# Layer 1's edge pass of a graph network, run backwards with its queries read in edge order

## The diff under test

`edges0` also stores its finished rows in edge order into a new table `x1_edges`, one plain 256 KB store for each group. `edges1` walks the groups, and the edges in them, from the last to the first. The target rows come from `x1_edges` by a plain load. Such a row is complete only at the last edge of a run, so a mask (1 there, 0 elsewhere) is multiplied into its scale and shift, and a scan along the reversed run carries q on. Maximum, denominator and numerator are carried by reversed scans, and the scatter takes place at the first edge of a run. The indices come by small loads from memory instead of copies on GpSimd. The rectification moves to ScalarE, the product of weights and values to GpSimd; the moments are taken by `bn_aggr`, the biases of k and v join the edge weights as a 17th row, and the two exponents come from one difference. Row buffers have four slots, and every stage has its own lag, up to 7 instead of 5.

```diff
+            v.scalar_tensor_tensor(out=cols[:, 7, :], in0=same[:, :], scalar=float(NOWHERE), in1=dst_f[:, :],
+                                   op0=ALU.mult, op1=ALU.max).then_inc(s_cols, 1)
+            v.tensor_copy(coef[:, 3, 0:GROUP - 1], same[:, 1:GROUP])
+            chain(v.tensor_copy(coef[:, 3, GROUP - 1:GROUP], same_next[:, :]))
+            v.tensor_scalar(cols[:, 8, :], coef[:, 3, :], -1.0, 1.0, ALU.mult, ALU.add)
...
+            def put_rows(g, slot, turn):
+                two = slot % 2
+                sp.wait_ge(s_out, g + 1)
+                sp.sem_inc(s_go, 1)
+                sp.dma_start(dram["x1_edges"][bass.ds(g, 1), :, :].rearrange("o p c -> (o p) c"), fold(outrow[:, two, :, :])).then_inc(s_put[two], 16)
...
+            skewed(sp, GE, (load_sources, 0), (load_targets, 1), (load_runs, 2), (load_ends, 4), (put_rows, 6), width=4)
...
+            def load_targets(g, slot, turn):
+                if after(g, 4):
+                    sp.wait_ge(s_rect, g - 3)
+                    sp.sem_inc(s_go, 1)
+                sp.dma_start(rows[:, slot, TILES:K, :].rearrange("p k c -> p (k c)"),
+                             dram["x1_edges"][bass.ds(GE - 1 - g, 1), :, :].rearrange("o p c -> (o p) c")).then_inc(s_dst[slot], 16)
...
+            skewed(sp, GE, (load_sources, 0), (load_targets, 0), (load_mask, 1), (load_attr, 2), (load_runs, 3), (load_ends, 6), width=4)
...
-                pool.tensor_copy(gidx[:, slot, :].rearrange("p (k o) -> p k o", o=1), index_of(keep, GE, (0, 2), g)).then_inc(s_gidx, 1)
...
-                for k in range(K):
-                    pool.indirect_dma_start(rows[:, slot, k, :], None, dram["x1"], bass.IndirectOffsetOnAxis(ap=gidx[:, slot, k:k + 1], axis=0)).then_inc(s_rows[slot], 16)
...
+                for k in range(TILES):
+                    pool.indirect_dma_start(rows[:, slot, k, :], None, dram["x1"], bass.IndirectOffsetOnAxis(ap=src_i[:, slot, k:k + 1], axis=0)).then_inc(s_rows[slot], 16)
...
+            def weigh(g, slot, turn):
+                two = slot % 2
+                pool.wait_ge(s_prob, g + 1)
+                pool.wait_ge(s_vT, g + 1)
+                if after(g, 2):
+                    pool.wait_ge(s_scan, g - 1)
+                pool.tensor_tensor(pv[:, two, :], prob[:, two, :], vT[:, two, :], ALU.mult).then_inc(s_pv, 1)
+
+            def shifts(g, slot, turn):
+                two = slot % 2
+                pool.wait_ge(s_spread, g + 1)
                 if after(g, 2):
                     pool.wait_ge(s_norm, g - 1)
-                pool.tensor_tensor(factor[:, slot, :], spreads[:, slot, :], half[:, :], ALU.pow).then_inc(s_factor, 1)
+                pool.tensor_tensor(factor[:, two, :], spread2[:, two, :], half[:, :], ALU.pow).then_inc(s_factor, 1)
                 pool.wait_ge(s_factor, g + 1)
-                pool.tensor_tensor(shift[:, slot, :], lessmean2[:, slot, :], factor[:, slot, :], ALU.mult).then_inc(s_shift, 1)
+                pool.wait_ge(s_mask[slot], 16 * (turn + 1))
+                if after(g, 2):
+                    pool.wait_ge(s_norm, g - 1)
+                pool.tensor_tensor(factor[:, two, TILES:K], factor[:, two, TILES:K], mask[:, slot, :], ALU.mult).then_inc(s_masked, 1)
+                pool.wait_ge(s_masked, g + 1)
+                pool.tensor_tensor(shift[:, two, :], lessmean2[:, two, :], factor[:, two, :], ALU.mult).then_inc(s_shift, 1)
...
+            skewed(pool, GE, (gather, 0), (weigh, 5), (shifts, 3), (scatter, 7), width=4)
...
+            def rectify(g, slot, turn):
+                two = slot % 2
+                act.wait_ge(s_mean, g + 1)
+                if after(g, 2):
+                    act.wait_ge(s_norm, g - 1)
+                for k in range(K):
+                    last = act.activation(rectified[:, two, k, :], rows[:, slot, k, :], ACT.Relu, bias=minus[:, two, k:k + 1])
+                last.then_inc(s_rect, 1)
...
+                act.wait_ge(s_diff, g + 1)
+                if after(g, 1):
+                    act.wait_ge(s_prob, g)
+                    act.wait_ge(s_fade, g)
+                act.activation(clamp[:, 0, :], diff[:, two, :], ACT.Relu, scale=-1.0).then_inc(s_clamp, 1)
+                act.activation(clamp[:, 1, :], diff[:, two, :], ACT.Relu).then_inc(s_clamp, 1)
+                if after(g, 2):
+                    act.wait_ge(s_scan, g - 1)
+                act.wait_ge(s_clamp, 2 * g + 1)
+                act.activation(prob[:, two, :], clamp[:, 0, :], ACT.Exp, scale=-1.0).then_inc(s_prob, 1)
+                act.wait_ge(s_clamp, 2 * g + 2)
+                act.activation(fade[:, two, :], clamp[:, 1, :], ACT.Exp, scale=-1.0).then_inc(s_fade, 1)
...
+            skewed(act, GE, (exponents, 5), (rectify, 2), (normalise, 3), (values, 4), (columns, 3), width=4)
...
+            def row_moments(g, slot, turn):
...
+                for k in range(K):
+                    last = v.bn_aggr(moment1[:, two, k, :], stats1[:, two, k, :])
+                last.then_inc(s_moment1, 1)
...
+            def queries(g, slot, turn):
+                two = slot % 2
+                v.wait_ge(s_q, g + 1)
+                v.wait_ge(s_runs[slot], 16 * (turn + 1))
+                if after(g, 2):
+                    v.wait_ge(s_qk, g - 1)
+                v.tensor_tensor_scan(query[:, two, ::-1], runs[:, slot, 1, ::-1], p_q[:, ::-1],
+                                     0.0 if isinstance(g, int) and g == 0 else query[:, 1 - two, 0:1], ALU.mult, ALU.add).then_inc(s_query, 1)
...
+                v.tensor_tensor_scan(top[:, two, GROUP - 1::-1], p_score[:, ::-1], runs[:, slot, 0, ::-1],
+                                     -HUGE if first else top[:, 1 - two, 0:1], ALU.max, ALU.add).then_inc(s_top, 1)
...
+                v.tensor_tensor(diff[:, two, :], p_score[:, :], top[:, two, 1:GROUP + 1], ALU.subtract).then_inc(s_diff, 1)
...
+                v.tensor_tensor_scan(denom[:, two, ::-1], fade[:, two, ::-1], prob[:, two, ::-1], carry(denom), ALU.mult, ALU.add)
                 v.wait_ge(s_pv, g + 1)
-                v.tensor_tensor_scan(numer[:, slot, :], fade2[:, slot, :], pv[:, :], carry(numer), ALU.mult, ALU.add).then_inc(s_scan, 1)
...
+            skewed(v, GE, (finish, 7), (accumulate, 6), (rectified_stats, 3), (queries, 4), (rectified_moments, 3), (score, 4), (spreads, 3),
+                   (row_stats, 1), (running_top, 4), (row_moments, 1), (differences, 4), (row_means, 1), (denominators, 6), width=4)
...
-                    last = v.tensor_scalar(rectified[:, slot, k, :], rows[:, slot, k, :], mean[:, k:k + 1], 0.0, ALU.subtract, ALU.max)
...
-                v.tensor_tensor(fade[:, :], top[:, slot, 0:GROUP], barrier[:, slot, :], ALU.add).then_inc(s_fade, 1)
-                v.tensor_tensor(prob[:, slot, :], p_score[:, :], top[:, slot, 1:GROUP + 1], ALU.subtract)
-                v.wait_ge(s_fade, 2 * g + 1)
-                v.tensor_tensor(fade2[:, slot, :], fade[:, :], top[:, slot, 1:GROUP + 1], ALU.subtract).then_inc(s_fade, 1)
...
-            skewed(v, GE, (first_norms, 1), (running_top, 3), (accumulate, 4), (finish, 5), (score, 2), width=4)
...
+                pe.matmul(p_q[:, :], weight[:, 2, :], xT[:, two, 1, :], start=True, stop=True).then_inc(s_q, 1)
+                for i, bank, signal in ((0, p_k, s_k), (1, p_v, s_v)):
+                    pe.matmul(bank[:, :], weight[:, i, :], xT[:, two, 0, :], start=True, stop=False)
+                    for j in range(TILES):
+                        last = pe.matmul(bank[:, j * P:(j + 1) * P], w_edge[:, i, j, :], attrT[:, two, :], start=False, stop=(j == TILES - 1))
+                    last.then_inc(signal, 1)
...
-            skewed(pe, GE, (scores, 3), (turn_back, 5), (turns, 2), (project, 2), peel=2, width=4)
...
+            skewed(pe, GE, (project, 4), (scores, 4), (turn_back, 6), (turns, 3), width=4)
```

More of the change, by code:

```diff
@@ L280, in _ @@
                 v.tensor_copy(parts[:, i, :], turned[i][:, :]).then_inc(s_taken, 1)
+            for i in range(4):
+                v.wait_ge(s_turned, i + 3)
+                v.tensor_copy(record_i[:, :, i, :], turned[(2 + i) % 5][:, :].rearrange("p (j g) -> p g j", g=GE)).then_inc(s_taken, 1)
             for i in range(3):
[L282 to L287, removed]
+                v.wait_ge(s_turned, i + 7)
+                last = v.tensor_copy(record_f[:, :, i, :], turned[1 + i][:, :].rearrange("p (j g) -> p g j", g=GE))
             last.then_inc(s_record, 1)
@@ L323, in _ @@
             pe.wait_ge(s_cols, 1)
[L324 removed]
+            for at, kind in enumerate((3, 4, 0, 1, 2, 7, 5, 6, 8)):
                 if at >= 5:
@@ L578, in finish @@
                     act.wait_ge(s_scatter[two], 64 * turn)
+                    act.wait_ge(s_put[two], 16 * turn)
                 act.activation(outrow[:, two, :, :], p_out[:, :, :], ACT.Copy).then_inc(s_out, 1)
@@ L1048, in edges1 @@
     K = 2 * TILES
+    EK = TILES * EDGE_C
+    full = E // GROUP
+    assert GE - full == 1
```

(134 more changed lines are left out.)

268 lines of the change are left out of this document (135 added, 133 removed).

## The computation

```python
h = jnp.maximum(_layernorm(x), 0.0)             # x is layer 0's output
xn = _layer_norm(h, ln1_g, ln1_b)
q, k, v = xn @ Wq + bq, xn @ Wk + bk, xn @ Wv + bv      # 4 heads of 32
e = edge_attr @ We
kj, vj = k[src] + e, v[src] + e
alpha = jnp.sum(q[dst] * kj, axis=-1) / np.sqrt(32)
m = jax.ops.segment_max(alpha, dst)
p = jnp.exp(alpha - m[dst])
denom = jax.ops.segment_sum(p, dst)
out = jax.ops.segment_sum(p / denom[dst] * vj, dst)
# then skip, gate, layer norm and MLP for each node
```

## Baseline

| | |
|---|---|
| median of 3 runs | 7256.99 us (7256.88 to 7261.82) |
| profiled execution, its own time | 7254.17 us |
| span of its profile | 7252.9 us |
| busy in the span | PE 5805.9, PEld 4249.5, DVE 6117.7, ACT 3450.5, POOL 5014.8 us |
| gathers of `edges1`, first and last start | 3019.9 and 4894.6 us |
| 3200 to 4800 us (inside `edges1`), busy | PE 1134.10, DVE 1197.80, ACT 602.89, POOL 1184.18 us |
| the same stretch, granted TensorE clock | 0.61 |
| 330 to 2900 us, granted TensorE clock | 0.96 |

### Profiler output for the unedited kernel

The page is one execution under the profiler, slowest core; times in us unless marked ns, Lnnn a source line. Parts: engine busy times, 40 slices in busy tenths (PEclk is TensorE's granted clock), DMA queues, the critical chain, the costliest instruction groups (busy, mean ns, idle before and its releaser), DMA issues. The chain is left out here.

```text
span 7252.9 us, 138804 instructions
## 1 busy us (share of the span) xinstructions
PE 5805.9 (80%) x33864; PEld 4249.5 (59%) x33864; DVE 6117.7 (84%) x19726; ACT 3450.5 (48%) x8144; POOL 5014.8 (69%) x5696
## 2 busy tenths in 40 slices
PE   7788888877777777677776776774999999999999
PEld 3577777766666666444443443443666666666666
DVE  8899999978888888677777777777999999999997
ACT  0367777743333333233333333333555555555555
POOL 0388888877777777667777777774666666666665
PEclk9899999999999999765656656666999999999999
DMA  7266666643333333211111111111222222222221
GB/s 296 92 208 212 211 210 210 211 130 84 88 90 91 91 93 93 69 43 46 50 50 50 53 52 51 53 53 44 71 70 70 70 70 70 70 70 70 69 69 59
DMA packets 613250, 698.83 MB, mean 96 GB/s; under 512 B 181023, under 2 KB 384966, under 8 KB 609354
## 3 DMA queue, kind: packets, MB, share of 16 engines
q1 hardware_dynamic: 531402, 531.56, 22.8%
q0 software_dynamic: 81536, 164.42, 8.0%
HBM read 349.94 MB, written 361.29 MB: 98 GB/s over the span
## 5 line engine op out<-in xcount | busy, mean ns | idle before, releaser
L1157 POOL DMA_INDIRECT e_rows<-x,e_gidx x784 | 788.8, 1006 | 295.5 <-issue 210.7
L609 DVE TENSOR_TENSOR e_prod<-e_wide,e_ps_aggs 128x2048 f32<-128x2048 f32 x392 | 878.0, 2282 | 30.3 <-ACT e_ps_aggs L566 29.8
L655 PE MATMUL e_ps_sum<-ident,e_prod 128*128 128x128 f32 x6272 | 784.2, 280 | 109.8 <-DVE e_prod L609 86.8
L1786 PEld LDWEIGHTS n_ps_y<-n_w,n_hidden 128*128 128x128 f32 x6272 | 790.5, 194 | 133.0 <-issue 95.6
L1786 PE MATMUL n_ps_y<-n_w,n_hidden 128*128 128x128 f32 x6272 | 856.8, 284 | 0.0
L1515 POOL TENSOR_TENSOR n_scales<-n_spreads,n_half 128x8 f32<-128x8 f32 x196 | 320.6, 1636 | 749.7 <-DVE n_spreads L1683 749.7
L655 PEld LDWEIGHTS e_ps_sum<-ident,e_prod 128*128 128x128 f32 x6272 | 708.4, 144 | 174.2 <-DVE e_prod L609 173.7
L1781 PE MATMUL n_ps_hid<-n_x3T,n_w 128*128 128x512 f32 x1568 | 809.0, 619 | 0.2 <-ACT n_x3T L1569 0.2
L1587 ACT ACTIVATE n_normed<-n_rectified,n_shift,n_scales 128x128 f32<-128x128 f32 x784 | 322.9, 482 | 543.7 <-POOL n_shift L1517 543.7
L1575 ACT ACTIVATE n_hidden<-n_ps_hid,n_b 128x512 f32<-128x512 f32 x784 | 515.1, 677 | 88.7 <-PE n_ps_hid L1781 82.5
L1178 POOL DMA_INDIRECT attended<-e_outrow,e_sidx x392 | 395.0, 1008 | 206.8 <-issue 90.8
(11 more groups left out here) (276 smaller groups left out, 16719.7 us busy)
## 6 DMA issues: line engine op xcount, KB each, us to landing
attended<-pre_zeros SPq DMA_DIRECT2D x28, 1792.0 KB, 43.2
bases<-n_bases SPq DMA_DIRECT2D x196, 256.0 KB, 2.7
wide<-n_softmax SPq DMA_DIRECT2D x196, 256.0 KB, 3.0
x<-n_x SPq DMA_DIRECT2D x196, 256.0 KB, 2.9
wide<-n_x SPq DMA_DIRECT2D x196, 256.0 KB, 3.0
n_rows<-x SPq DMA_DIRECT2D x196, 256.0 KB, 2.6
n_attended<-attended SPq DMA_DIRECT2D x196, 256.0 KB, 3.0
n_rows<-in_x SPq DMA_DIRECT2D x195, 256.0 KB, 2.8
```

Source lines behind the costliest of these rows:

```text
L609: v.tensor_tensor(prod[:, j, :, :].rearrange("p k (h d) -> p k h d", h=HEADS0), wide[:, slot, j, 0:HM].rearrange("p (h k o) -> p k h o", k ...
L655: last = pe.matmul(tile, prod[:, j, k, :], ident[:, :], start=False, stop=(k == MIX - 1), is_transpose=True)
L1157: pool.indirect_dma_start(rows[:, slot, k, :], None, dram["x1"], bass.IndirectOffsetOnAxis(ap=gidx[:, slot, k:k + 1], axis=0)).then_inc(s_ ...
L1786: last = pe.matmul(p_y[slot % 2][:, j, :], hidden[:, k, j * P:(j + 1) * P], w2[:, k, :], start=False, stop=(k == CH - 1 and j == TILES - 1))
```

## On the chip

Run time went down by 6.2%.

The changed kernel takes 6806.92 us (median of 4 runs, 6802.66 to 6812.8) against 7258.11 us before (7256.88 to 7261.82). The ratio is 0.9378 with a 95% interval of 0.9362 to 0.9394: 451 us faster. The profiled execution took 6802.66 us, its span is 6801.4 us.

What follows compares the result with a forecast made beforehand. GpSimd was taken to bound layer 1's edge pass before, the circle through TensorE at a mixed clock after: 98 x (19.3 - 15.4) = 382 us less, plus about 20 and 15 us, gives 347 us less, 6910 us, range 6790 to 7050.

Steps and rivals of the forecast that it cites:

- GpSimd's transfers bounded the edge pass: Layer 1's edge pass: GpSimd has no slack in a 19.3 us group; four gathers fewer take 5.1 us off it.
- How the new loop is bound: Layer 1's edge pass after the change: TensorE's mixed clock sets 15.4 us a group; no other engine reaches 14 us.
- the sum: Whole kernel: 98 x (19.3 - 15.4) = 382 us less, about 20 and 15 us added back, 347 us less, 6910 us.
- the circle through TensorE: Layer 1's edge pass, spreads through score: about 13.5 us at the fast clock, 17.3 at the slow, 15.4 expected mixed.
- The terms for engines: Layer 1's edge pass, busy per group: GpSimd about 13.9 us, VectorE 12.5 to 13.5, ScalarE about 10.5.
- Filling, draining and the store: Two more stages of lag add about 20 us; the extra 256 KB store per group in layer 0's edge pass about 15.
- The way it could have been slower: Layer 1's edge pass: backward scans at twice 1.3 us, 20.2 us a group, about 7370 us; any slower ending had chance 0.05.
- the silent one: Stages outside the diff, such as layer 1's node pass: no term in the forecast, so implicitly zero change.
- the slack given to GpSimd: Layer 1's edge pass: GpSimd at about 13.9 us in a 15.4 us group, so 1.5 us of slack.

## Looking back

### Why the prediction was right, and what it did not see

The forecast was 6910 us with a range of 6790 to 7050 us; 6806.92 us lies inside, near its lower end. The cause of most of the gain was forecast rightly: GpSimd's transfers bounded the edge pass, and four fewer free it. How the new loop is bound was half right, and one part of the outcome was not in the sum at all. That the total came near is in part luck: without 100 us that nobody forecast the kernel would have taken about 6907 us, and the smaller misses cancel.

**The main cause.** Of the 451 us, 399 us come from layer 1's edge pass, where a group of 512 edges went from 19.24 to 14.97 us. GpSimd's stream of indirect transfers had been the bound: eight gathers and four scatters of about 1.3 us each, pauses included; from 3400 to 4400 us of the trace before, no wait of GpSimd for another engine is listed. Putting the four gathers by target back into the otherwise changed kernel gave 7250.77 us, a group of 19.48 us. Putting one plain load of the same size in their place in the otherwise unchanged kernel gave 6964.84 us, a group of 16.40 us. So the four ways of combining the parts read:

| a group of `edges1`, us | eight gathers | four gathers |
|---|---|---|
| old order, scans and engines | 19.24 | 16.40 |
| new order, scans and engines | 19.48 | 14.97 |

The removal of the gathers is necessary for all of the edge pass's gain. The rest (four slots, new lags, rectification on ScalarE, fewer operations on VectorE) gains nothing while GpSimd is the bound and 1.43 us a group once it is not. It doesn't relieve GpSimd itself: the index copies go (2.2 us with their waits), but the product and the mask come, and GpSimd's busy time for a group with eight gathers is 15.4 us with the rest and 14.2 us without. VectorE's busy time for a group went from 14.5 us, with the gathers alone removed, to 11.8 us (710.03 of 900 us, of 14.97). How the 1.43 us divide between lighter VectorE and new lags was not tried.

**The bound of the new loop.** The prediction took GpSimd at about 13.9 us and said that the circle through TensorE, at a clock that stays mixed, would set about 15.4 us; the circle is normalise, turn, project, score, and the next group's spreads behind it on VectorE. So it gave GpSimd 1.5 us of slack, and that is wrong: in the changed kernel GpSimd waits for other engines only 22.1 of 900 us, 0.4 us a group. Nearly all of it is for the spreads (52 groups of 59), so the circle does end last, but only just. Two runs bear on this. With the product moved from GpSimd (1.28 us less there) to VectorE (0.68 us more there) a group was 14.76 us, only 0.2 us less, and GpSimd waited 1.3 us of it. With the small edge matmuls left out as well it was 13.64 us, and GpSimd waited only 3.8 of 900 us; with the product's 1.28 us on top, an estimate, that would be 14.9 us. GpSimd and the circle are level in the changed kernel. Whether a shorter circle alone would have helped it was not tried. The granted clock was 0.71 from 3300 to 4200 us where it had been 0.60 in the same stretch before; that may be why the circle came out below the 15.4 us, which no run separates. With 14.97 for 15.4 and 19.24 for 19.3, 97 groups make 414 us where the sum had 382.

**The terms for engines.** GpSimd was put too low: it needs about 14.6 of the 14.97 us. The prediction's own terms (19.3 less 5.1 and 2.2, plus 1.1 and 0.2) make 13.3 us and not the 13.9 it gave. The product took 1.28 us, not 1.1, the scatters 1.10 us on average, not 1.01, and the pauses before the scatters 0.46 us each, not 0.30. VectorE was put at 12.5 to 13.5 us, where its terms make 11.4 to 13.0, and is busy 11.8; ScalarE at 10.5 and is busy 9.1 (545.40 of 900 us, of 14.97), with 2.43 us for eight rectifications. VectorE and ScalarE did not decide.

**Filling, draining and the store.** Two more stages of lag were put at 20 us of filling and draining. That (the stage less 97 groups) grew from 69 to 84 us; the longer setup before the first gather, 16.5 us more, had no term: 32 us in all. The extra store of 256 KB a group in layer 0's edge pass was put at 15 us; the stage grew by 1.5 us, as it hides behind work that was there.

**What the sum lacked.** The node pass of layer 1, in which nothing was changed, became 100 us shorter; the pass of layer 0 up to its edge stage 25 us longer. Both were implicitly zero. The first is explained. The change left VectorE's loop of the node pass 65 instructions further on in its stream. In the kernel before, that loop stopped for about 3 us once in each turn (137.4 us over 45 turns), and 237 packets of instructions were fetched during the pass, against 14 after. With 65 one-element memsets put ahead of that loop in the kernel before, and nothing else, the kernel took 7154.15 us instead of 7255.46, and the packets fell to 13. The eight kernels of this study divide without exception: four have 237 to 239 packets in this pass, and their row loads span 2178 to 2199 us; four have 13 to 15 packets, and their row loads span 2094 to 2102 us.

The Trainium skill, "Runtime: NRT & Kernel Launch", section "Instruction fetch mechanics", states that an engine holds two blocks of 16 KiB, 256 instructions each, and that a taken branch to a block outside them has to wait for a fetch. The loop in question is 293 instructions long as built, so by that rule its place decides whether it touches two blocks or three. The traces agree that the place decides: same loop, other place, no packets and no gap. Which places are bad comes out otherwise than a count of blocks has it, and here the measurement decides. Counted in the programs as built, the loop begins at instruction 2601, 2606 or 2740 of VectorE's stream in the four kernels with the gap and at 2664, 2666 or 2700 in the four without. Only 36 neighbouring places of each 256 make 293 instructions touch three blocks, and 2601 and 2740 cannot both be among them. That stays open.

The 25 us in the first passes are not explained. All five kernels with the changed first stage show 24 to 33 us there, the three with the old one at most 2.5 us; there are no extra instruction packets (8 against 9 in the node pass of layer 0), and ScalarE's wait for the store of `wide` is slightly longer (300.7 against 290.0 us in 1000 us). It was not tried.

**The way it could have been slower.** The prediction named backward scans at twice the price of forward ones. They take 1.26 to 1.28 us, as forward ones do.

The book in one line: forecast 347 us less; edge pass and its setup 20 us better than forecast (382.5 against 362), the store of layer 0's edge pass 13.5 us cheaper, the first passes 24.6 and a gap 4.8 us longer, the unchanged node pass 99.9 us shorter; together 451.5 us. Without the node pass the sum would have been 351.6 us against the 347 forecast, and that closeness is 34 us of terms put too dear against 29 us of terms left out. The steps that failed are the silent one, that stages outside the diff keep their time (the node pass lost 99.9 us), and the slack given to GpSimd (0.4 us measured, 1.5 forecast).

### What to carry to other kernels

Here the engine whose listed waits were nearly all its own issues was the bound (5.7 and 3.8 of 900 us for others in two runs), and until it was relieved, no reordering of the others paid: the same rest of the change was worth nothing and then 1.43 us a group. When one engine is relieved, the next bound may stand close behind (14.6 us of GpSimd; 14.8 us of the circle through TensorE, with the product on VectorE), so the sum needs both. To move work from one of two level engines to the other tests neither alone. And before an experiment or a change is judged, look for idle time that nothing released, once in each turn of a loop, together with packets of the instruction queue: it moves with the place of the code and was worth 4 to 5% of an unchanged stage (99.9 of 2266.3 us, and 105.0 with the memsets alone).

### What the runs showed of the hardware

- The place of a loop in an engine's stream alone changed a kernel by 101 us (7255.46 to 7154.15 us). It struck three times here: in the node pass before the change, in the edge pass of one experiment (83.4 us in 900 us), and in the node pass again where 40 memsets in an earlier stage had cured the edge pass.
- GpSimd's work stretches an operation of VectorE, and the reverse is seen too. In the changed kernel a 128x8 operation of VectorE, elsewhere 0.16 us, took 0.95 us and ended as GpSimd's product did; and an indirect issue of GpSimd, elsewhere 0.97 us, took 1.72 us under two scans of VectorE. Timeline of the changed kernel:

```profile
3813.64 1.28 POOL L1195 TENSOR_TENSOR e_pv<-e_prob,e_vT 128x512 f32<-128x512 f32 x1
3814.01 0.95 DVE L1352 TENSOR_SCALAR e_lessmean<-e_moment 128x8 f32<-128x8 f32 x1
...
3820.47 1.27 DVE L1407 TENSOR_TENSOR_SCAN e_denom<-e_fade,e_denom,e_prob 128x512 f32<-128x512 f32 x1
...
3820.80 1.72 POOL L1218 DMA_INDIRECT attended<-e_outrow,e_end_i  x1 [0.31 <-issue]
...
3821.66 1.26 DVE L1409 TENSOR_TENSOR_SCAN e_numer<-e_fade,e_numer,e_pv 128x512 f32<-128x512 f32 x1
```

  With the product moved from GpSimd to VectorE (and 40 memsets ahead of VectorE's edge pass), the same 128x8 operation fell from 525 to 169 ns on average. It stands right before the spreads that GpSimd waits for, so the product on GpSimd also cost 0.36 us there. From 3300 to 4200 us, first the changed kernel, then that one:

```profile
L1352 DVE TENSOR_SCALAR e_lessmean<-e_moment 128x8 f32<-128x8 f32 x59 | 31.0, 525 | 0.0
```

```profile
L1348 DVE TENSOR_SCALAR e_lessmean<-e_moment 128x8 f32<-128x8 f32 x60 | 10.1, 169 | 0.0
```

  The Trainium skill, "SBUF — State Buffer", section "SBUF: two separate sides", describes a port pair that the two engines take from each other as a lock, for a whole instruction; these rows agree with it. That the scans are what stretches GpSimd's issue no run here isolated.
